# Softmax exponentials in PSUM for VectorE, whole pairs of key tiles for GpSimd, maxima six heads ahead, another order at the end of attention

**Trace summary.** One profiled execution on the slowest core, in us unless ns is written; L12 is line 12 of the kernel. 1 busy time (PEld: TensorE's weight loads), 2 busy tenths in 40 slices (PEclk: granted clock), 3 DMA queues, 4 the chain that ended last, 5 costly groups with the idle time before them and its releaser, 6 DMA issues.

```text
span 324.0 us, 4671 instructions; the slowest of 8 cores (317.4 to 324.0 us)
## 1 busy us (share of the span) xinstructions
PE 276.9 (85%) x1796; PEld 150.5 (46%) x1796; DVE 203.3 (63%) x296; ACT 151.7 (47%) x213; POOL 62.5 (19%) x71
## 2 busy tenths in 40 slices
PE   0299969999988887666977769999999999999995
PEld 0299924464545654343533634444444444444442
DVE  1295879898999899979983673625343525351113
ACT  1525585534248999866665233424242434331110
POOL 1001100000006866687881200000000000000000
PEclk9999999995999999978978758889999999999999
DMA  5999894699500800068004415051400000000003
GB/s 161 358 333 330 299 301 115 88 117 123 64 16 2 206 8 19 2 157 249 1 2 194 147 50 194 0 196 21 173 2 0 0 0 2 0 0 2 1 0 129
DMA packets 8277, 32.93 MB, mean 102 GB/s; under 512 B 1184, under 2 KB 4896, under 8 KB 6176
## 3 DMA queue, kind: packets, MB, share of 16 engines
q1 hardware_dynamic: 8256, 32.64, 37.0%
HBM read 27.92 MB, written 1.05 MB: 89 GB/s over the span
## 4 chain that ended last, share of the span: by engine, by line
PE 53%; DVE 15%; DMA 8%; issue 7%; ACT 7%; POOL 4%; SPq 3%; POOLq 1%; ACTq 0%; DVEq 0%
PE ring L428 20%; PE pair L428 14%; PE pair L640 12%; DMA mods_w<-in_t 6%; DVE mx L1026 5%; POOL probs L385 3%; DVE probs L1081 3%; ACT p L774 3%; DMA attn_area<-qhl 2%; DVE probs L1077 2%; PE ring L545 2%; PE pair L563 2%; PE pair L469 1%; ACT probs L781 1%; SPq L299 1%
## 5 line engine op out<-in xcount | busy, mean ns | idle before, releaser
L428 PE MATMUL pair<-nx,attn_area 128*128 128x512 f16 x192 | 46.3, 401 | 2.4 <-DVE nx L980 2.4
L385 POOL TENSOR_TENSOR probs<-p,probs 128x512 f16<-128x512 f32 x32 | 44.4, 1389 | 19.7 <-ACT probs L781 14.3
L640 PE MATMUL pair<-hT,attn_area 128*128 128x512 f16 x192 | 44.3, 383 | 0.0
L428 PE MATMUL ring<-nx,attn_area 128*128 128x512 f16 x192 | 43.8, 385 | 0.0
L1026 DVE TENSOR_REDUCE mx<-pair 128x2 f32<-128x1024 f32 x32 | 38.2, 1214 | 1.4 <-PE pair L520 1.3
L774 ACT ACTIVATE p<-pair 128x1024 f32<-128x1024 f32 x32 | 33.1, 1034 | 7.7 <-POOL probs L385 5.0
L428 PEld LDWEIGHTS pair<-nx,attn_area 128*128 128x128 f16 x192 | 19.6, 102 | 27.8 <-issue 6.7
L545 PE MATMUL ring<-v,probs 128*128 128x65 f16 x512 | 19.2, 197 | 13.0 <-POOL probs L385 8.9
L428 PEld LDWEIGHTS ring<-nx,attn_area 128*128 128x128 f16 x192 | 19.0, 99 | 23.4 <-issue 3.2
L640 PEld LDWEIGHTS pair<-hT,attn_area 128*128 128x128 f16 x192 | 18.9, 99 | 23.1 <-issue 1.8
L1081 DVE TENSOR_TENSOR probs<-p,probs 128x512 f16<-128x512 f32 x32 | 26.8, 838 | 1.0 <-ACT probs L781 0.4
(11 more groups left out here) (128 smaller groups left out, 369.8 us busy)
## 6 DMA issues: line engine op xcount, KB each, us to landing
mods_w<-in_gud SPq DMA_DIRECT2D x4, 1536.0 KB, 7.8
mods_w<-in_t SPq DMA_DIRECT2D x1, 3072.0 KB, 13.7
attn_area<-qhl SPq DMA_DIRECT2D x24, 128.0 KB, 7.2
stage<-in_gud SPq DMA_DIRECT2D x2, 1536.0 KB, 7.7
probs<-in_gud SPq DMA_DIRECT2D x2, 1536.0 KB, 6.8
probs<-in_w_proj SPq DMA_DIRECT2D x4, 512.0 KB, 9.2
mods_w<-in_t SPq DMA_DIRECT2D x1, 2048.0 KB, 19.3
attn_area<-in_wqkvo SPq DMA_DIRECT2D x2, 1024.0 KB, 23.1
```

The lines of the kernel that those rows point to most:

```text
L385: nc.gpsimd.tensor_tensor(probs[:, h % 2, 1, keys], p32[:, j, S:2 * S], probs[:, h % 2, 0, keys], ALU.subtract).then_inc(p_lo_second, 1)
L428: mm = nc.tensor.matmul(ps, lhs(p, k), rhs(q, k), start=(k == 0 and p + q == 0), stop=(k == KT - 1 and (p, q) == PARTS[-1]))
L640: mm = nc.tensor.matmul(bank[m], wdn[:, f // GF % 4, p, f % GF, m * P:(m + 1) * P], hT[:, q, f % 3, :], start=(f == 0 and p + q == 0), sto ...
```

**Timings so far.**

| | before |
|---|---|
| time, median of 3 | 322.97 us |
| profiled execution: its own time, span of the slowest core | 325.95 us, 324.0 us |
| spans of the eight cores | 317.4 to 324.0 us |
| busy PE, DVE, ACT, POOL | 276.9, 203.3, 151.7, 62.5 us |
| GpSimd subtraction L385, 32 times | 44.4 us |
| first exponential L774, 32 times | 33.1 us |
| maxima L1026, 32 times | 38.2 us |

**Task.**

```python
x  = rmsnorm(x) * rms_weight * (1 + scale) + shift        # from cond, ternary weights
nx = rmsnorm(x) * w_norm1 * (1 + scale1) + shift1         # from a two-layer MLP of cond
q, k, v = nx @ wq + bq, nx @ wk + bk, nx @ wv + bv        # q and k rotated
probs = softmax(q k^T / sqrt(32))
x  = x + (probs v) @ wo + bo
nx = rmsnorm(x) * w_norm2 * (1 + scale2) + shift2
x  = x + (gelu(nx @ w_gate) * (nx @ w_up)) @ w_down
```

**Change tried.** For each head one half of the keys is the "vector half" (the first two key tiles, for the last head the last two): ScalarE writes its exponential back into the PSUM pair, and VectorE takes the low part of both tiles in one instruction from there. The other half is written to `p32`, now one buffer for each of two heads, and GpSimd takes both its tiles in one instruction. The high part comes from ScalarE, except the vector half of heads 10 to 14, which VectorE casts. ScalarE no longer copies a part of P·V; VectorE sums the two parts in a reduction. LEAD is 6, three pairs are used until head 13 instead of 11, P·V of the last head stands ahead of nine output projection matmuls, the last head's scaling is on VectorE, and `output_low` of the last block precedes `group_low(0, 1)`.

```diff
-LEAD = 7
+LEAD = 6
 AFTER_QK = [ ...
-            ("max", 4, 1), ("mt", 0), ("max", 5, 0), ("v", 3, 0), ("max", 5, 1), ("v", 3, 1), ("max", 6, 0), ("t2", 3), ("max", 6, 1)]
+            ("max", 4, 1), ("mt", 0), ("max", 5, 0), ("v", 3, 0), ("max", 5, 1), ("v", 3, 1), ("t2", 3)]
-TWO_PAIRS = H - HT - 1
+TWO_PAIRS = H - 3
-def high_by_vector(h, j):
-    return 1 + j if h >= LATE else 0
+def vector_half(h):
+    return 0 if h < H - 1 else 1
+def high_by_vector(h):
+    return LATE <= h < H - 1
+HIGH_CASTS = [h for h in range(H) if high_by_vector(h)]
...
-            def second_low(h, j):
-                if h >= 2 and j == 0:
+            def pool_low(h):
+                j = 1 - vector_half(h)
+                if h >= 2:
                     k, uses = RING[("pv", h - 2)]
                     pool.wait_ge(ring_filled[k], uses + 1)
                 n, before = PAIR[("probs", h, j)]
-                pool.wait_ge(*exp_done(h, j))
...
-                keys = slice((2 * j + 1) * S, 2 * (j + 1) * S)
-                nc.gpsimd.tensor_tensor(probs[:, h % 2, 1, keys], p32[:, j, S:2 * S], probs[:, h % 2, 0, keys], ALU.subtract).then_inc(p_lo_second, 1)
+                pool.wait_ge(p_exp, 2 * h + j + 1)
+                pool.wait_ge(pair_free[n], before + 1)
+                keys = slice(2 * j * S, 2 * (j + 1) * S)
+                nc.gpsimd.tensor_tensor(probs[:, h % 2, 1, keys], p32[:, h % 2, :], probs[:, h % 2, 0, keys], ALU.subtract).then_inc(p_lo_pool, 1)
...
-                if h == 0:
+                if h == 0 or h == H:
                     continue
...
             for m in range(2):
                 project_output(m, KT - 2)
+            probs_v(H - 1)
             pe.wait_ge(pair_free[0], PAIR_USES[0])
             for k in range(KT - 1):
                 project_output(2, k)
-            probs_v(H - 1)
...
                 act.wait_ge(pair_filled[n], before + 1)
-                if h:
-                    act.wait_ge(p_lo_first, 2 * (h - 1) + j + 1)
-                    act.wait_ge(p_lo_second, 2 * (h - 1) + j + 1)
-                nc.scalar.activation(p32[:, j, :].rearrange("p (k s) -> p k s", k=2), pairs[n][:, :, :], ACT.Exp, scale=1.0 / SQRT_HD).then_inc(exp_done(h, j)[0], 1)
...
+                if j == vector_half(h):
+                    if not high_by_vector(h):
+                        nc.scalar.activation(hi, pairs[n][:, :, :], ACT.Exp, scale=1.0 / SQRT_HD).then_inc(p_hi, 1)
+                    nc.scalar.activation(pairs[n][:, :, :], pairs[n][:, :, :], ACT.Exp, scale=1.0 / SQRT_HD).then_inc(p_exp, 1)
+                else:
+                    if h >= 2:
+                        act.wait_ge(p_lo_pool, h - 1)
+                    nc.scalar.activation(p32[:, h % 2, :].rearrange("p (k s) -> p k s", k=2), pairs[n][:, :, :], ACT.Exp, scale=1.0 / SQRT_HD).then_inc(p_exp, 1)
+                    nc.scalar.activation(hi, pairs[n][:, :, :], ACT.Exp, scale=1.0 / SQRT_HD).then_inc(pair_free[n], 1)
-            def copy_pv(h):
...
+                if high_by_vector(h):
+                    nc.vector.tensor_copy(hi, pairs[n][:, :, :]).then_inc(p_cast, 1)
+                    dve.wait_ge(p_cast, HIGH_CASTS.index(h) + 1)
+                else:
+                    dve.wait_ge(p_hi, h + 1 - sum(g < h for g in HIGH_CASTS))
+                nc.vector.tensor_tensor(lo, pairs[n][:, :, :], hi, ALU.subtract).then_inc(pair_free[n], 1)
+                dve.wait_ge(pair_free[n], before + 1)
+                dve.sem_inc(p_lo_vector, 1)
...
-                nc.vector.tensor_tensor(osb[:, :, h * HD:(h + 1) * HD], ps[:, :, 0:HD], pvl[:, h % 2, :, :], ALU.add).then_inc(ring_free[k], 1)
+                o = osb[:, :, h * HD:(h + 1) * HD]
+                nc.vector.tensor_reduce(o, ps[:, :, 0:2 * HD].rearrange("p t (i d) -> p t d i", i=2), AX_X, ALU.add).then_inc(ring_free[k], 1)
+                if h == H - 1:
+                    dve.wait_ge(ring_free[k], before + 1)
+                    nc.vector.tensor_tensor(o, o, rden[:, h % 2, :].rearrange("p (t o) -> p t o", o=1).to_broadcast([P, TT, HD]), ALU.mult).then_inc(o_set, 1)
...
             add_pv(H - 1)
+            output_low(KT - 1)
             group_low(0, 1)
-            output_low(KT - 1)
```

More of the change, by code:

```diff
@@ L187, in block_kernel @@
         rden = sb("rden", [P, 2, TT])
-        pvl = sb("pvl", [P, 2, TT, HD])
         y32 = sb("y32", [P, 2, S])
@@ L252, in block_kernel @@
         nm_step, nm_set, mrow_in = sem("nm_step"), sem("nm_set"), sems("mrow_in", KT)
-        p_exp, p_hi, p_lo_first, p_lo_second = sem("p_exp"), sem("p_hi"), sem("p_lo_first"), sem("p_lo_second")
-        pv_copied, o_set = sem("pv_copied"), sem("o_set")
+        p_exp, p_hi, p_lo_vector, p_lo_pool = sem("p_exp"), sem("p_hi"), sem("p_lo_vector"), sem("p_lo_pool")
+        p_cast, o_set = sem("p_cast"), sem("o_set")
         ot_hi = sem("ot_hi")
@@ L266, in ring_read @@
             return ring_free[k], before + 1
[L268 to L273, removed]
         def vec(name):
@@ L402, in _ @@
                 if h < H:
-                    for j in range(2):
-                        second_low(h, j)
+                    pool_low(h)
                     if (h + LEAD) % HT == HT - 1 and h + LEAD < H:
                         negated_maxima((h + LEAD) // HT)
-                if h == 0:
+                if h == 0 or h == H:
                     continue
@@ L539, in probs_v @@
                 ps, filled = ring_turn("pv", h)
-                pe.wait_ge(p_lo_first, 2 * h + 2)
-                pe.wait_ge(p_lo_second, 2 * h + 2)
+                pe.wait_ge(p_lo_vector, h + 1)
+                pe.wait_ge(p_lo_pool, h + 1)
                 for s in range(TT):
@@ L770, in exponentials @@
                 act.wait_ge(pair_filled[n], before + 1)
-                if h:
-                    act.wait_ge(p_lo_first, 2 * (h - 1) + j + 1)
-                    act.wait_ge(p_lo_second, 2 * (h - 1) + j + 1)
-                nc.scalar.activation(p32[:, j, :].rearrange("p (k s) -> p k s", k=2), pairs[n][:, :, :], ACT.Exp, scale=1.0 / SQRT_HD).then_inc(exp_done(h, j)[0], 1)
-                tiles = 2 - high_by_vector(h, j)
-                if tiles == 0:
-                    return
                 if h >= 2 and j == 0:
@@ L780, in exponentials @@
                     act.wait_ge(ring_filled[k], uses + 1)
-                nc.scalar.activation(probs[:, h % 2, 0, 2 * j * S:(2 * j + tiles) * S].rearrange("p (k s) -> p k s", k=tiles), pairs[n][:, 0:tiles, :],
-                                     ACT.Exp, scale=1.0 / SQRT_HD).then_inc(pair_free[n], 1)
-            def copy_pv(h):
[L785 to L789, removed]
+                hi = probs[:, h % 2, 0, 2 * j * S:2 * (j + 1) * S].rearrange("p (k s) -> p k s", k=2)
+                if j == vector_half(h):
[7 more added lines that the diff above has]
+                    nc.scalar.activation(hi, pairs[n][:, :, :], ACT.Exp, scale=1.0 / SQRT_HD).then_inc(pair_free[n], 1)
             def output_high(i):
@@ L812, in _ @@
                     exponentials(h, j)
-                if h:
-                    copy_pv(h - 1)
                 for _, n in within_step(h):
@@ L821, in _ @@
                 group_high(0, c)
-            copy_pv(H - 1)
             group_high(1, 0)
@@ L1063, in _ @@
                     late.append(n)
+            for n in late:
+                v_low(n)
             def probs_low(h, j):
+                if j != vector_half(h):
+                    return
                 n, before = PAIR[("probs", h, j)]
-                if j == 0 and h >= 2:
+                if h >= 2:
                     k, uses = RING[("pv", h - 2)]
                     dve.wait_ge(ring_filled[k], uses + 1)
[L1071 to L1081, removed]
+                dve.wait_ge(p_exp, 2 * h + j + 1)
+                hi, lo = (probs[:, h % 2, a, 2 * j * S:2 * (j + 1) * S].rearrange("p (k s) -> p k s", k=2) for a in range(2))
+                if high_by_vector(h):
[6 more added lines that the diff above has]
+                dve.sem_inc(p_lo_vector, 1)
             def add_pv(h):
@@ L1086, in add_pv @@
                 ps = ring[k][:, 0:TT * VW].rearrange("p (t c) -> p t c", t=TT)
-                dve.wait_ge(pv_copied, h + 1)
+                dve.wait_ge(ring_filled[k], before + 1)
                 if h >= 2:
```

**Effect.** Run time went up by 2.3%.

The kernel after the change takes 330.9 us, median of 4 runs (330.21 to 332.11); the kernel before took 323.21 us in the same comparison (three runs of 322.9 to 323.44 and one of 344.57). The ratio is 1.0232, 95% interval 1.0201 to 1.0263: slower by about 7.7 us. The forecast was 318.9 us. Some executions of any kernel are several per cent longer, with some cores at a lower clock: medians here count them, ratios and intervals do not.

The account below looks back on a forecast made before the run. The prediction held that short loops between engines, none saturated, set attention's pace. Its terms, -2.0 + 2.5 - 2.6 - 2.0 = -4.1 us, gave 318.9 us, range 315.0 to 324.0.

Parts of the forecast that it names:

- The stretch before attention: Before attention, on VectorE's chain of maxima: two maxima leave, two slots of about 1.2 us, forecast -2.0 us.
- The heads with maxima: Early attention heads, about 4.4 us apart before: VectorE's loop becomes 4.7 us, ten heads at +0.25, forecast +2.5 us.
- the loop inside VectorE's queue: In heads with maxima, VectorE's forecast cycle: 1.2 + 1.2 + 0.65 + 1.2 + 0.45 = 4.7 us a head.
- The heads without maxima: Late attention heads: heads 10 to 12 gain 0.8 us each, 13 and 14 about 0.1 each, forecast -2.6 us.
- The faster loop: In heads without maxima: 3.6 us a head instead of 4.39, as GpSimd's two tiles need no VectorE cast.
- The end: Last head: scaling 1.31 us to about 0.3, TensorE's idle 0.93 and part of 0.92 go, forecast -2.0 us.
- The way to the other side: Early heads: held PSUM pair stops scores 1 us instead of 0.25, ten times; 7.5 us more, 326 us; slower overall 0.14.
- GpSimd's 2.13 us instruction: GpSimd's work on two tiles in attention, forecast at 2.4 to 2.7 us within the 3.6 us loop without maxima.

**Why the prediction was wrong.**

The main cause of the measured 7.7 us: VectorE, reading its exponentials from PSUM, gives a head's first PSUM pair back only after its subtraction. The second scores for row maxima that TensorE computes in that head need this pair, and the next head's scores stand behind them in TensorE's program. Nine heads took 47.93 us where they took 40.58 (medians of eight cores). Put alone into the kernel before, this hold cost as much as the whole change: 331.8 us, ratio 1.030 (1.019 to 1.041), beside 1.023 (1.020 to 1.026) for the change. With the hold taken out of the kernel after, by VectorE's exponentials written to SBUF first and the float16 part second, the ratio to before fell from 1.023 to 1.011 (1.003 to 1.019).

- **The stretch before attention, forecast -2.0 us: right in size, but not kept.** The first exponential began 2.1 us sooner (92.54 for 94.64). The first head then took 1.6 us more up to its product with V, in the new loop.
- **The heads with maxima, forecast +2.5, measured +7.35: this step failed.** The prediction saw the pair and the order, but closed the loop inside VectorE's queue: maximum, subtraction, a short idle, maximum, sum, 4.7 us. Its sizes came out (1.22 us for the subtraction, 0.70 for the idle), but this loop does not bind. The one that does goes over three engines: two exponentials (0.91 and 1.11 up to VectorE's start), the subtraction with its hand-over (1.28), the second maxima (0.45), the modulation layer (0.81) and the next head's scores until ScalarE starts (0.63), 5.19 us from one head to the next, where the kernel before took 4.2 to 5.1 us a head (core 4). Before, ScalarE gave the pair back and the subtraction of about 1.3 us was outside this loop. In heads where transposes stand at this place too, with ScalarE's answers to them, the steps in and behind them took 5.7 to 7.1 us (core 0); the shortest of the nine steps were 4.4 to 4.8.
- **TensorE's clock was no term of the sum.** From the first product with V to the tenth, the cores before ran at a granted clock of 0.96 to 1.00 (four of eight at 1.00) and those after at 0.85 to 0.95, with pieces at the lower of the two levels, 1.2 GHz, that begin after waits of 1.1 to 2.4 us for VectorE's subtraction. The hold alone, put into the kernel before, took the median from 0.99 to 0.86. With the exponentials in SBUF, two cores of one run with the same instructions took 42.8 us at 1.00 and 47.9 at 0.82, or 28 us for a whole unit of clock. By that slope the 0.06 between the medians of before and after (0.99 and 0.93) is 1.7 of the 7.35 us, an estimate, and the added waits are the rest. This share goes back to the hold as well: the hold alone lowered the clock, and where the pair was given back early again it was 0.96. The Trainium skill, in "TensorE: Matmul & The Clock Gate", section "A second HAM failure mode: psum-queue depth-cycling", tells of short idles between groups of matmuls, as PSUM is cycled through, that let the clock swing between its two levels and cost throughput; these traces agree, with 8 waits of 1.0 us on average for a PSUM pair and 0.94 granted (core 0) for 1.00 (core 4 before).
- **The heads without maxima, forecast -2.6, measured -1.6.** The faster loop was reached late: on core 0 the first two of five heads still took 4.7 us, the other three 3.4 to 4.1, where they had been 4.4. The clock was 0.92 for 0.85 (medians), which the forecast had not counted, so that part of the gain may be the clock's. Between the products with V of heads 9 and 15 TensorE still waited 2.9 us in three waits for GpSimd and 2.4 in three for VectorE's subtraction (core 0). With maxima seven heads ahead, one more head of this kind, the same stretch took 18.76 us for 20.66, at a clock of 1.00.
- **The end, forecast -2.0, measured +1.9: this step failed too.** TensorE's wait of 0.93 us for the scaling on GpSimd went, as forecast (the scaling took 0.29 us on VectorE); the one of 0.92 stayed. A new one of 2.42 us came on all eight cores: the forecast moved the last product with V ahead of nine matmuls and took it for ready, and it was not. VectorE waited 3.2 us for ScalarE's last exponential and ended its subtraction, which the product needs, 1.7 us into TensorE's wait; then came the sum that frees a bank for the product, 0.7 us more, though VectorE had been idle before. Before, the nine matmuls filled such time: the last product came without a wait. On cores whose clock stayed up the way from head 14's product with V to the last transposes grew from 7.8 us (before, core 0) to 9.1 (after, core 3); on six of eight cores a fall to the lower level began at this wait (before, on four, at a wait of 1.93 us one head earlier), and the 15 matmuls behind the product took up to 4.7 us for 3.4. Timelines of the kernel after, core 3, TensorE and then VectorE:

```profile
173.61 1.16 PE L542 MATMUL ring<-v,probs 128*128 128x65 f16 x32 [2.42 <-DVE osb L1083]
174.61 3.40 PE L560 MATMUL pair<-nx,wqkvo 128*128 128x512 f16 x15
177.84 0.60 PE L550 MATMUL ring<-ident,osb 128*128 128x128 f32 x4
```

```profile
171.62 1.23 DVE L1070 TENSOR_TENSOR probs<-pair,probs 128x1024 f16<-128x1024 f32 x1 [3.19 <-ACT pair L775]
173.06 0.18 DVE L1081 RECIPROCAL rden<-ring 128x4 f32<-128x4 f32 x1 [0.21 <-DVE probs L1070]
173.16 0.39 DVE L1083 TENSOR_REDUCE osb<-ring 128x128 f32<-128x256 f32 x1
```

- **The way to the other side** named this very hold, at 1 us a head and 326 us. TensorE did wait 8 times, 1.0 us each. The whole cost was larger, 330.9 us, since the clock, the first head and the end came on top.
- **GpSimd's 2.13 us instruction**, forecast at 2.4 to 2.7 and taken into the loop of the late heads only, is the second limit of the early ones. With the hold gone, TensorE waited 6.6 us for it (core 1); with GpSimd on the first half as well, those waits were gone and the kernel took 321.1 us, ratio 0.9953 (0.9916 to 0.999) to before.

What stays open: how the 7.35 us divide exactly between waits and clock, since no run held the clock fixed; whether the next head's scores ahead of the second maxima in TensorE's program would have avoided the wait with the hold in place; and what the end is worth with the nine matmuls ahead of the last product again, or with VectorE's sum ahead of its subtraction. None of these was tried.

**What to carry to other kernels.**

When an operand is moved to PSUM, count the time that its bank stays taken, and ask which matmul needs this bank next and what stands behind that matmul in TensorE's order: here 1.3 us more of hold in a head cost more than everything the engines saved. Ask too whether the saving needs the move: here VectorE's subtraction over both tiles took 1.22 us from PSUM and as long from SBUF. Close a loop over all engines that it passes, with everything that TensorE does between the freed bank and the next start, and do not stop at the busiest queue. Waits of TensorE can cost twice: here its clock fell with them, from 0.99 to 0.86 when the hold alone was added.

**What the runs showed of the hardware.**

- The same program on two cores of one run differed by 5.1 us over nine heads (42.81 and 47.92) at a granted clock of 1.00 and 0.82.
- GpSimd's subtraction took 1.15 to 1.67 us for 512 columns before, and 2.12 for 1024 after, in every instance (core 4); VectorE's took 0.67 to 1.45 us for 512 columns from SBUF, and 1.22 for 1024 from PSUM. The Trainium skill, in "SBUF — State Buffer", section "Who interferes with whom", says that a VectorE instruction with two inputs in SBUF and a GpSimd instruction that reads SBUF exclude each other on a shared port. The trace before agrees: where VectorE started 0.27 us behind GpSimd (at 114.60 us, core 4) it took 1.44 us, and where GpSimd had just ended (at 121.64) it took 0.68.
- The gain in GpSimd's time did not need PSUM, though. With VectorE's exponentials of heads 0 to 9 back in SBUF and GpSimd on the first half, GpSimd's instruction took 2.12 to 2.13 us in every instance and VectorE's 1.21 to 1.42. GpSimd's subtractions then came to 34.0 us, as with PSUM (34.0) and for 44.4 before, and VectorE's busy time to 191.7 us, for 192.3 and 203.3. What saved the time, then, is one instruction over two tiles for two over one each, at different times on the two engines. In the heads with maxima the saving did not show: 41.33 us in that kernel, for 40.58 before.
